# A recommendation tower in chunks: dense layers later in the chunk, the first chunk's ids spread by a matmul, and the last tile's transfers on three queues

### Which function is being tuned?

```python
e = jnp.stack([tbl_0[ids[:, 0]], ..., tbl_26[ids[:, 26]]], axis=1)      # (2048, 27, 128)
xactions = jnp.einsum('bfd,bgd->bfg', e, e)
z = xactions[:, _TRIL_I, _TRIL_J]                                        # (2048, 351)
h = jnp.concatenate([z, dense_ctx], axis=1)
h = jnp.maximum(h @ W_top1 + b_top1, 0.0)                                # 367 -> 512
h = jnp.maximum(h @ W_top2 + b_top2, 0.0)                                # 512 -> 256
y = h @ W_top3                                                           # 256 -> 1
```

### What was edited?

Three things are changed. In `STEPS` the layers of the chunk before move back: layer 1 from between the selects to behind turn1 2, its second half and layer 2 to between the products. The first chunk's ids are loaded once (9 x 256), turned to float, and spread to 128 partitions by nine matmuls with a matrix `pick` that has ones in one row, into PSUM banks that ScalarE copies to `ids_rep`; in the first chunk VectorE makes a table's masks ahead of its low part, and turns stand one select earlier. At the end the transfers of the last tile go over the queues of SyncE, ScalarE and GpSimd instead of SyncE and GpSimd.

```diff
+STEPS_0 = [("select", 0), ("turn0", 0), ("select", 1), ("turn0", 1), ("select", 2), ("turn0", 2), ("select", 3),
+           ("turn0", 3), ("select", 4), ("turn0", 4), ("select", 5), ("turn1", 0), ("select", 6), ("turn1", 1),
+           ("select", 7), ("select", 8), ("turn1", 2)] + PRODUCTS[0:4] + [("turn1", 3)] + PRODUCTS[4:8] + [
+           ("turn1", 4)] + PRODUCTS[8:]
...
-         ("select", 4), ("turn0", 3), ("select", 5), ("turn0", 4), ("layer1", 0), ("select", 6), ("turn1", 0),
-         ("layer1", 1), ("turn1", 1), ("select", 7), ("turn1", 2), ("select", 8), ("turn1", 3), ("layer2", 0),
-         ("turn1", 4)] + PRODUCTS[0:10] + [("layer3", 0)] + PRODUCTS[10:]
+         ("select", 4), ("turn0", 3), ("select", 5), ("turn0", 4), ("select", 6), ("turn1", 0), ("select", 7),
+         ("turn1", 1), ("select", 8), ("turn1", 2), ("layer1", 0), ("turn1", 3)] + PRODUCTS[0:2] + [
+         ("layer1", 1)] + PRODUCTS[2:5] + [("layer2", 0)] + PRODUCTS[5:8] + [("turn1", 4)] + PRODUCTS[8:12] + [
+         ("layer3", 0)] + PRODUCTS[12:]
...
+STEPS_LAST = STEPS + [("last1", 0), ("last2", 0), ("last3", 0), ("last1", 1), ("last2", 1), ("last3", 1)]
...
             sp.dma_start(ids_all[:], ids_gathered).then_inc(ids_loaded, 16)
-            load_ids_rep(0)
+            sp.dma_start(ids_first[:], ids_selected[:, 0:CHUNK]).then_inc(ids_first_loaded, 16)
...
+                if j == 0:
+                    for s in range(QUAD):
+                        store_z(sp, z_last[j], z_half[j], s, z_last_stored[j])
+                    sp.wait_ge(z_last_stored[j], 16 * QUAD)
+                    for c in range(KC):
+                        for s in range(QUAD):
+                            load_spans(sp, packed_last, j * TILE, z_last[j], c, s, last_ready[j][c])
+                else:
+                    store_z(sp, z_last[j], z_half[j], 0, z_last_stored[j])
+                    store_z(sp, z_last[j], z_half[j], 1, z_last_stored[j])
+                    sp.wait_ge(z_last_stored[j], 16 * 3)
+                    sp.wait_ge(z_last_by_pool, 16)
+                    for s in range(QUAD):
+                        load_spans(sp, packed_last, j * TILE, z_last[j], 0, s, last_ready[j][0])
...
+            pool.wait_ge(z_by_act, BANKS // 2 * CHUNKS)
+            pool.wait_ge(z_by_dve, BANKS // 2 * CHUNKS)
+            store_z(pool, z_last[1], z_half[1], 3, z_last_by_pool)
+            pool.wait_ge(z_last_stored[1], 16 * 3)
+            pool.wait_ge(z_last_by_pool, 16)
+            for s in range(QUAD):
+                load_spans(pool, packed_last, TILE, z_last[1], REST, s, last_by_pool)
...
+            pe.wait_ge(pick_made, 1)
+            pe.wait_ge(ids_first_made, 1)
+            for i in range(N_SELECTED):
+                pe.matmul(ps_ids[i // 2][:, i % 2 * CHUNK:(i % 2 + 1) * CHUNK], pick[:, i, :], ids_first_r[:],
+                          start=True, stop=True).then_inc(ids_spread, 1)
+            pe.wait_ge(ids_first_placed, len(ps_ids))
...
+            def store_last_part():
+
+                act.wait_ge(z_by_act, BANKS // 2 * CHUNKS)
+                act.wait_ge(z_by_dve, BANKS // 2 * CHUNKS)
+                store_z(act, z_last[1], z_half[1], 2, z_last_stored[1])
+
+            def load_last_part():
+
+                act.wait_ge(z_last_stored[1], 16 * 3)
+                act.wait_ge(z_last_by_pool, 16)
+                for s in range(QUAD):
+                    load_spans(act, packed_last, TILE, z_last[1], 1, s, last_ready[1][1])
...
                     if kind == "last1":
+                        if i == 0:
+                            store_last_part()
+                            load_last_part()
                         last_relu1(i)
...
+            for n in range(len(ps_ids)):
+                i = 2 * n
+                tables_in = min(2, N_SELECTED - i)
+                act.wait_ge(ids_spread, i + tables_in)
+                copy(ids_rep[:, i:i + tables_in, :].rearrange("p i s -> p (i s)"), ps_ids[n][:, 0:tables_in * CHUNK]
+                     ).then_inc(ids_first_placed, 1)
             for i in range(RAW_AHEAD):
                 make_hi(i)
...
+            dve.tensor_copy(pick[:], ident[0:N_SELECTED, 0:N_SELECTED].unsqueeze(2).broadcast_to(
+                [N_SELECTED, N_SELECTED, P])).then_inc(pick_made, 1)
+            dve.wait_ge(ids_first_loaded, 16)
+            dve.tensor_copy(ids_first_r[:], ids_first[:]).then_inc(ids_first_made, 1)
...
             for i in range(N_SELECTED):
+                for at in range(NS):
+                    if SETS[at][0] == i:
+                        make_one_hot(0, at)
                 rows = slice(BLOCK_AT[i], BLOCK_AT[i] + BLOCKS[i])
                 dve.wait_ge(hi_made, i + 1)
                 dve.tensor_tensor(table_lo[:, rows, :].rearrange("p b d -> p (b d)"), raw_table(i),
                                   table_hi[:, rows, :].rearrange("p b d -> p (b d)").bitcast(F32),
                                   ALU.subtract).then_inc(lo_made, 1)
-                for at in range(NS):
-                    if SETS[at][0] == i:
-                        make_one_hot(0, at)
```

More of the change, by code:

```diff
@@ L77 @@
          for c, ((r0, r1), (d0, d1)) in enumerate(zip(KPARTS, DENSE_ROWS))]
-DENSE_DMAS = sum(d1 > d0 for d0, d1 in DENSE_ROWS)
 READS = [QUAD + (d1 > d0) + (c == REST) for c, (d0, d1) in enumerate(DENSE_ROWS)]
@@ L94 @@
 PRODUCTS = [("product", n) for n in range(BANKS)]
[L96 to L99, removed]
+STEPS_0 = [("select", 0), ("turn0", 0), ("select", 1), ("turn0", 1), ("select", 2), ("turn0", 2), ("select", 3),
+           ("turn0", 3), ("select", 4), ("turn0", 4), ("select", 5), ("turn1", 0), ("select", 6), ("turn1", 1),
+           ("select", 7), ("select", 8), ("turn1", 2)] + PRODUCTS[0:4] + [("turn1", 3)] + PRODUCTS[4:8] + [
+           ("turn1", 4)] + PRODUCTS[8:]
 STEPS = [("select", 0), ("select", 1), ("turn0", 0), ("select", 2), ("turn0", 1), ("select", 3), ("turn0", 2),
-         ("select", 4), ("turn0", 3), ("select", 5), ("turn0", 4), ("layer1", 0), ("select", 6), ("turn1", 0),
-         ("layer1", 1), ("turn1", 1), ("select", 7), ("turn1", 2), ("select", 8), ("turn1", 3), ("layer2", 0),
-         ("turn1", 4)] + PRODUCTS[0:10] + [("layer3", 0)] + PRODUCTS[10:]
-STEPS_LAST = STEPS[:-BANKS - 2] + PRODUCTS[0:6] + [("layer3", 0)] + PRODUCTS[6:8] + [("turn1", 4)] + PRODUCTS[8:] + [
-              ("last1", 0), ("last2", 0), ("last3", 0), ("last1", 1), ("last2", 1), ("last3", 1)]
-assert STEPS[-BANKS - 2] == ("turn1", 4)
+         ("select", 4), ("turn0", 3), ("select", 5), ("turn0", 4), ("select", 6), ("turn1", 0), ("select", 7),
[3 more added lines that the diff above has]
+STEPS_LAST = STEPS + [("last1", 0), ("last2", 0), ("last3", 0), ("last1", 1), ("last2", 1), ("last3", 1)]
 assert NT <= 5 and NS % SET_RING == 0 and all(ROWS[f] % RP == 0 for f in SELECTED)
@@ L125 @@
 assert len(ONE_HOT_AFTER) == AHEAD
-LAST_BY_SYNC = [(0, 1, 2, 3), (0, 1)]
-LAST_BY_POOL = [(), (2, 3)]
 def steps(k):
@@ L154, in dlrm_program @@
         table_lo = nc.alloc_sbuf_tensor_at("table_lo", [RP, sum(BLOCKS), DIM], F32R, offset=raw_at)
+        ids_first = sb("ids_first", [N_SELECTED, CHUNK], I32)
+        ids_first_r = sb("ids_first_r", [N_SELECTED, CHUNK], F32R)
+        pick = sb("pick", [N_SELECTED, N_SELECTED, P], F32R)
         row_id = sb("row_id", [RP, sum(BLOCKS)])
@@ L185, in dlrm_program @@
             "p (s g u) -> p s g u", s=QUAD, g=NG1) for j in range(TILES)]
+        ps_ids = [ps_g[:, n, :] for n in range(G_RING)] + [ps_m[:].rearrange("p n s -> p (n s)"),
+                                                           ps_t[:].rearrange("p n s -> p (n s)")]
+        assert 2 * CHUNK == 512 and 2 * len(ps_ids) >= N_SELECTED
         ps_last1 = [[ps_t[:, n, :] for n in range(N1)],
@@ L195, in dlrm_program @@
         rows_gathered = [[sem(f"rows_gathered{j}_{i}") for i in range(NT)] for j in range(TILES)]
+        ids_first_loaded = sem("ids_first_loaded")
+        ids_first_made = sem("ids_first_made")
+        pick_made = sem("pick_made")
+        ids_spread = sem("ids_spread")
+        ids_first_placed = sem("ids_first_placed")
         ids_rep_loaded = [sem(f"ids_rep_loaded{q}") for q in range(N_SELECTED // IDS_PIECE)]
@@ L215, in dlrm_program @@
         z_last_stored = [sem(f"z_last_stored{j}") for j in range(TILES)]
-        z_last_by_pool = [sem(f"z_last_by_pool{j}") for j in range(TILES)]
+        z_last_by_pool = sem("z_last_by_pool")
         last_ready = [[sem(f"last_ready{j}_{c}") for c in range(KC)] for j in range(TILES)]
-        last_by_pool = [[sem(f"last_by_pool{j}_{c}") for c in range(KC)] for j in range(TILES)]
+        last_by_pool = sem("last_by_pool")
         l1_made = sem("l1_made")
@@ L264, in load_ids_rep @@
                     i = q * IDS_PIECE
-                    if not is_first(k):
-                        sp.wait_ge(one_hot_made, NS * (k - 1) + sets_through(i + IDS_PIECE - 1))
+                    sp.wait_ge(one_hot_made, NS * (k - 1) + sets_through(i + IDS_PIECE - 1))
```

(18 more changed lines are left out.)

### What did one profiled run look like?

How to read it: one execution, slowest core, us unless ns; L and a number is a source line. 1 busy time by engine, 2 the same in 40 slices (tenths; PEclk the granted TensorE clock), 3 DMA queues, 4 the chain that set the end, 5 groups by cost and what they waited for, 6 DMA issues and landing times.

```text
span 460.3 us, 8252 instructions
## 1 busy us (share of the span) xinstructions
PE 380.7 (83%) x2984; PEld 362.3 (79%) x2984; DVE 233.9 (51%) x245; ACT 186.1 (40%) x342; POOL 284.2 (62%) x311
## 2 busy tenths in 40 slices
PE   0055899879996999789996999699996999699846
PEld 0045889869995999779995999689995999689746
DVE  0088856921585336922594347822593347722301
ACT  2035753715343532625352543525352534534301
POOL 6788777777777777777757774777737773000040
PEclk9998899979999999979998999979997999889979
DMA  7999884445244733366234843346135533100120
GB/s 72 161 250 235 179 104 111 115 83 122 68 121 86 114 86 97 100 77 135 51 110 87 115 85 93 79 106 102 53 99 86 114 80 92 33 0 1 36 54 7
DMA packets 36591, 43.72 MB, mean 95 GB/s; under 512 B 19479, under 2 KB 29531, under 8 KB 36577
## 3 DMA queue, kind: packets, MB, share of 16 engines
q1 hardware_dynamic: 27105, 24.36, 30.8%
q0 software_dynamic: 9472, 19.16, 15.1%
HBM read 37.74 MB, written 5.76 MB: 94 GB/s over the span
## 4 chain that ended last, share of the span: by engine, by line
PE 56%; SPq 21%; DMA 16%; DVE 4%; issue 2%; ACT 1%
PE ps_g L409 20%; SPq L251 15%; PE ps_m L421 12%; DMA z_dram<-z 7%; PE ps_s L378 6%; PE ps_s L380 6%; PE ps_m L429 5%; DMA table_raw<-tbl_dram 5%; SPq L290 4%; PE ps_t L390 3%; DMA packed<-z_dram 3%; SPq L238 2%; DVE one_hot L615 2%; PE ps_m L437 1%; DVE z L524 1%
## 5 line engine op out<-in xcount | busy, mean ns | idle before, releaser
L342 POOL DMA_INDIRECT gathered<-tbl_dram,ids_now x288 | 277.9, 965 | 104.5 <-issue 84.1
L615 DVE TENSOR_TENSOR one_hot<-ids_rep,ps_r 125x1280 fp32r<-125x1280 int32 (+1 forms) x144 | 179.3, 1300 | 81.3 <-PE ps_s L380 81.3
L378 PE MATMUL ps_s<-one_hot,table_hi 125*128 125x256 f32 x624 | 160.7, 295 | 30.8 <-DVE one_hot L615 28.9
L380 PE MATMUL ps_s<-one_hot,table_lo 125*128 125x256 f32 x624 | 153.0, 283 | 0.0
L378 PEld LDWEIGHTS ps_s<-one_hot,table_hi 125*128 125x128 f32 x624 | 120.1, 192 | 33.4 <-issue 27.1
L380 PEld LDWEIGHTS ps_s<-one_hot,table_lo 125*128 125x128 f32 x624 | 119.8, 192 | 0.3
L409 PE MATMUL ps_g<-feats 128*108 128x104 f32 x1024 | 100.7, 259 | 1.2 <-ACT feats L529 1.2
L409 PEld LDWEIGHTS ps_g<-feats 128*108 128x108 f32 x1024 | 98.9, 175 | 1.7 <-ACT feats L529 1.0
L529 ACT ACTIVATE feats<-ps_t 128x512 f32<-128x512 f32 (+1 forms) x80 | 92.5, 1156 | 16.4 <-PE ps_t L390 16.4
L421 PE MATMUL ps_m<-packed,w_sb 128*128 128x256 f32 (+1 forms) x168 | 54.3, 489 | 29.9 <-DMA packed<-z_dram 29.9
L529 ACT ACTIVATE feats<-ps_s 128x256 f32<-128x256 f32 x72 | 49.9, 693 | 71.5 <-PE ps_s L380 70.3
(11 more groups left out here) (33 smaller groups left out, 81.4 us busy)
## 6 DMA issues: line engine op xcount, KB each, us to landing
ids_rep<-ids_selected_dram SPq DMA_DIRECT2D x24, 384.0 KB, 7.8
z_dram<-z SPq DMA_DIRECT2D x28, 175.5 KB
gathered<-tbl_dram,ids_now POOLq DMA_INDIRECT x288
table_raw<-tbl_dram SPq DMA_DIRECT2D x6, 448.0 KB
table_raw<-tbl_dram SPq DMA_DIRECT2D x3, 560.0 KB
packed<-z_dram SPq DMA_DIRECT2D x56, 29.2 KB
packed<-z_dram SPq DMA_DIRECT2D x28, 26.0 KB
z_last<-z SPq DMA_DIRECT2D x6, 87.8 KB
```

Of the source, the lines that this page charges most:

```text
L342: pool.indirect_dma_start(gathered[:, j, s, :], None, tables[GATHERED[s]], bass.IndirectOffsetOnAxis(ids_now[:, j, s:s + 1], 0),).then_inc ...
L378: pe.matmul(ps_s[:, i % 2, 0:CHUNK], table_hi[:, rows, :], picks, start=(first + b == 0), stop=False)
L380: mm = pe.matmul(ps_s[:, i % 2, 0:CHUNK], table_lo[:, rows, :], picks, start=False, stop=(first + b == BLOCKS[i] - 1))
L615: dve.tensor_tensor(one_hot[:, at % SET_RING, 0:n * CHUNK].rearrange("p (b s) -> p b s", b=n), ids_rep[0:RP, i, :].unsqueeze(1).broadcast_ ...
```

### How long did it take before?

| | before |
|---|---|
| time, median of 3 runs (lowest to highest) | 461.86 us (458.83 to 462.08) |
| the profiled execution: its time, its span | 462.09 us, 460.3 us |
| TensorE busy, share of the span | 380.7 us, 83% |
| GpSimd busy | 284.2 us, 62% |
| VectorE busy, ScalarE busy | 233.9 us, 186.1 us |
| end of TensorE's last product of chunk 0 (chain of waits) | 76.87 us |
| start of the first ten products of chunks 5 and 6 in the same chain | 320.08 us, 370.95 us |
| start of the first layer of the last chunk's tile 0, tile 1 | 443.94 us, 452.17 us |

### Did it help?

The kernel now needs 6.5% less time.

The kernel after takes 430.96 us (median of 4 runs, 430.53 to 431.18) against 460.93 us for the kernel before in the same comparison. The ratio is 0.9353, with a 95% interval of 0.9314 to 0.9393: about 30 us are gained, where 50 were forecast. The profiled execution took 431.18 us, its span is 429.3 us. One run of the kernel before, of the seven taken beside the experiments, was slow (466.59 us), and is left out of the medians and ratios given there.

A forecast was written before the change was run, and what follows sets the result against it. TensorE was taken to pace the loop, needing 44.5 us a chunk alone, with GpSimd (44.1 us) and VectorE's masks close behind. Sum: 461.9 - 40 (loop) - 11 (first chunk) + 1 (end) = 412 us, range 401 to 428.

The forecast's parts named there:

- The wait and the clock of the loop: In each loop chunk, layer 1's 3.6 us wait for `packed` and 2.8 us lost to low clock go: 6.4 us.
- 0.7 given back to masks and gathers: About 0.7 us a chunk taken back, as GpSimd's gathers (44.1 us) and VectorE's masks stand close behind TensorE.
- Seven times: In the loop, 5.7 us gained per chunk, seven times: 40 us.
- The first chunk: Selects end over 10 us earlier, then GpSimd's gathers bind; last product near 66 us instead of 76.87: 11 us gained.
- The end of the kernel: Tile 0's loads still set the last layers' start; ScalarE issues tile 1's loads ahead of ReLU: about 1 us lost.
- The rival of the prediction: Gathers and masks hold the loop at 50.9 us, start and tail lose: about 468 us; slower by over 1% 0.02.
- the ids' path at the start: Within the 468 us rival: ids going over VectorE, TensorE and ScalarE delay the first select; no separate size given.

### Why was the prediction half right?

The main cause of the measured outcome: moving the dense layers to after the selects took the wait for `packed` and the low clock out of six chunks, 5.45 us in each of five (51.1 to 45.7 us); but chunk 1, the first of the loop, lost 10.7 us instead of gaining, because the transfers that replicate the next chunk's ids held up a gather that TensorE needed at once. Leaving these transfers out of the changed kernel brought it from 430.96 to 419.29 us.

**The wait and the clock of the loop (forecast: 6.4 us gone, 0.7 given back to masks and gathers).** Right in what goes, and nearly in size: 5.45 us a chunk, and 0.0 us of idle time ahead of layer 1. The clock shows it too: before, the granted clock was 0.83 of full speed from 90 to 110 us, around one such wait; after, the profile's page shows nine tenths or more in every slice of the loop from chunk 2 on. A layer-1 half took 2.60 us at the full clock of 2.4 GHz, and 5.37 us where TensorE had waited before it. In the stall of chunk 1 the clock fell as well: it was granted at 0.50, the level of 1.2 GHz, from 96 to 108 us, and the first half of layer 1 behind it took 3.66 us. What is given back, 6.4 - 5.45 = 0.95 us, came from elsewhere than forecast: from 290 to 340 us TensorE waited 0.8 us for ScalarE's copies ahead of the products, a wait that a chunk of the old kernel (320 to 371 us) doesn't show, 0.2 us for masks, as there, and not at all for gathers. That 0.7 was near is luck.

**"Seven times": the same gain in every chunk of the loop.** This is the step that failed. Six chunks gained, the first of the seven lost 10.7 us. The forecast costed the gathers by GpSimd's issue alone, 44.1 us a chunk against TensorE's 44.5, and took landing for granted. It saw that GpSimd stood close behind, and did not ask what shares the DMA engines with the gathers where TensorE is closest to them. That place is turn1 2, the turn of the third group of gathers of a chunk's second tile. Before, the layer's wait for `packed` hid the danger: TensorE stood until 95.19 us in chunk 1 and then had layer 1 and selects ahead of turn1 2. In the whole old kernel no turn waited for a gather; their 6.7 us of idle time ended at ScalarE:

```profile
L390 PE MATMUL ps_t<-ident,gathered 128*128 128x128 f32 x288 | 45.1, 275 | 6.7 <-ACT feats L529 6.7
```

After, TensorE reached turn1 2 at 91.66 us; the last gather of that group, issued at 91.09 us in both kernels to within 0.06 us, landed at 105.50 us. Without the replicating transfers it landed at 93.55 us.

Of the 16.4 us by which chunk 1 fell short of the forecast, the transfers explain 11.3. Without them it took 50.9 us, a gain of 0.6 us and not 5.7: TensorE, with no gathers in hand, still waited 2.8 us for two of them at GpSimd's pace, and half a layer behind that ran 1.7 us longer at the lower clock.

The hold-up itself was not new, and the old kernel's trace showed it. There SyncE was held by masks that were still to be made and issued the three transfers of chunk 1 over 15.28 us; in the new kernel they go out within 2.95 us. But behind the first two the gathers nearly stopped in the old kernel as well, 0.07 MB in 9 us though GpSimd issued eight of them. This is its view of DMA queues from 95.5 to 104.5 us (q1 is SyncE's queue, q0 GpSimd's; packets, MB, share of the time of 16 DMA engines):

```profile
q1 hardware_dynamic: 709, 0.71, 41.6%
q0 software_dynamic: 34, 0.07, 4.1%
```

In the new kernel they moved 0.03 MB in 9.4 us; without the transfers, 0.52 MB. So what changed is not the hold-up but that TensorE ran into it.

The stall then buys room: GpSimd goes on issuing while TensorE stands, so from chunk 2 on the gathers are some 17 us ahead: in chunk 2 the last gather of the same group is issued at 136.10 us, and TensorE turns it at 153.01 us. The replicating transfers go out in every later chunk too and hold gathers up there (0.13 MB from 151.2 to 162 us), but cost nothing. With the ids transfers of one chunk left out the stall came one chunk later, 11.1 us of TensorE's time, and the kernel took 433.17 us.

**The first chunk (forecast: gathers bind, 11 us gained, last product near 66 us).** Off in size, and right only in part in what binds: 7.9 us, 68.96 us. The masks start early, as forecast, but the new step list puts the turns one select earlier, so TensorE, which keeps its order, waited 9.7 us in five waits for gathers between its selects (3.91, 1.94, 0.70, 1.94 and 1.22 us). The last of them ended at 39.03 us. From there to the first product, at 54.91 us, the chain of waits goes through selects and ScalarE's copies, and no later turn of the chunk waited for a gather, though the last one was issued at 53.56 us, about as forecast. That the five waits make up the missing 3 us was not tried.

In the whole change little of the 7.9 us arrived. With the new order of the layers alone the kernel took 433.29 us, 2.3 us more than with all three parts, in ranges that overlap (430.5 to 435.52 against 430.53 to 431.18 us), and in the profiled executions its chunk 1 ended about 0.1 us behind the whole change's. The first chunk's part alone, with the old order, gained 6 us (455.07 against 461.02). So that gain is real by itself, and in the whole change it went into a longer wait at the same gather schedule, which didn't move.

**The end of the kernel (forecast: about 1 us lost).** Right: in the old kernel the layers' second stage waited 0.6 us for ScalarE's ReLU, in the new one 1.5 us, because ScalarE issues its four loads first, and they have to wait until tile 1's part of z is stored. The chain of waits of the kernel after, from 395 to 430 us, shows the four loads (L259 on ACTq) ahead of the ReLU (L603):

```profile
411.73 1.95 DMA z_last<-z
...
413.70 0.87 ACTq L259
...
414.93 0.76 ACTq L259
...
415.72 0.77 ACTq L259
...
416.52 0.77 ACTq L259
...
417.33 0.38 ACT ids_rep L603
...
417.84 2.08 PE ps_s L481 x16
```

From the last product of tile 0 copied to this line it is 20.2 us (397.64 to 417.84); before, it was 19.3 us (429.45 to 448.79). The kernel with the new order of the layers and the old transfers at the end took 19.4 us (397.79 to 417.20), so the 0.8 us belong to the new transfers, as far as one profiled execution of each can tell.

**The range.** 401 to 428 us missed 430.96 us by 3 us. Neither the sum nor the rival has a stall of one chunk as large as the gain of three.

**The rival of the prediction (468 us: gathers and masks hold the loop at 50.9 us).** It did not come: the loop runs at 45.67 us. That is still hardly above what GpSimd needs, 36 x 1.25 = 45.0 us. Of its 468 us, 461.9 and 1 to 2 for the end leave 4 to 5 us for the ids' path at the start, for which the forecast names no row.

### What carries over to other kernels?

When a wait is taken away, ask what ran unseen behind it: transfers that shared its time now meet the next consumer. Price an asynchronous gather by when it lands beside the other traffic of that moment, not by when it is issued: the queue rows of the old kernel, stretch by stretch, showed that gathers moved 0.07 MB in 9 us behind the replicating transfers. Look first at the earliest iterations, where the consumer has no lead to draw on. A schedule of one engine that doesn't move (here the gathers) swallows any gain made ahead of it.

### What did the runs show of the hardware that was not expected?

The gathers were not slowed in proportion but nearly stopped, and the DMA engines were not full: from 88.6 to 98 us the replicating transfers took 32.2% of the 16 engines' time and the gathers 2.3%. In the kernel with the new order of the layers alone such transfers took 63.9% from 96.5 to 105 us, and the gathers moved 0.02 MB there; in the old kernel, 41.6% and 0.07 MB in 9 us. So the gathers nearly stopped whatever share the transfers took. Beside the read-back of `packed`, whose 1,334 packets are smaller still, the gathers kept their 0.41 MB in 8.5 us. As the replicating transfers ran out, the gathers that had been held up came together: two slices of 1.8 us from 103 us on moved 247 and 212 GB/s, against some 50 GB/s while nothing else ran.

The Trainium skill, page "DMA: Bandwidth & Descriptors", section "Queues, rings and completion order", says that each DMA engine takes turns between the queues that have work, a packet at a time. By that, gathers whose packets stood in the queue should have kept a share of these 9.4 us; the queue rows, 698 packets against 11, with eight gathers issued in that time, don't agree with it, and the measurement decides. Whether their packets stood there, and which resource held them (descriptors, the target's write side, an order between queues), no run here shows. In its section "Issuing engines are not separate DMA queues" the same page says that transfers of all issuing engines run on the same 16 DMA engines; the trace agrees as far as it goes: a transfer issued by SyncE delayed a gather issued by GpSimd by 12 us.
